# Vision-transformer tower on one core: a quarter of the corner weighting goes from VectorE to ScalarE, and its weights from PSUM to SBUF

## The chip, the core and the metric

One core of a Trainium2 chip runs the whole program. Its engines are TensorE (PE), VectorE (DVE), ScalarE (ACT), GpSimd (POOL) and SyncE (SP); each takes its instructions in its own order, and they wait for each other by semaphores. SBUF is the memory that all of them read and write; PSUM is the smaller one (eight banks of 2 KB for each of 128 partitions) into which TensorE writes and from which VectorE and ScalarE read. The metric is the device time of one execution in microseconds, here the median of three.

## The reference

Input are 32 images of 64 channels and 128 x 128 pixels. Three stages follow each other:

```python
# 1. deformable attention over a 32 x 32 grid of queries, 8 heads
q_feat  = bilinear_sample(feature_map, ref)                 # 4 corners, weighted
queries = q_feat @ W_q.T
h   = gelu(layer_norm(q_feat @ W_o1 + b_o1, ln_g, ln_b))
off = (h @ W_o2 + b_o2).reshape(B, Nq, NHEAD, 2) * 4.0
sampled = bilinear_sample(feature_map, ref + off * scale)   # 8 points per query, 4 corners each
k, v = sampled @ W_k.T, sampled @ W_v.T
out = softmax over the 8 points of (q . k / sqrt(8)), applied to v, head by head
# 2. h = h + an RWKV mixer (a running max and two running sums over 1025 tokens) and its FFN
# 3. h = h + a mixture of 32 experts, one expert chosen per token
```

The sampling in stage 1 is what matters here. For every query and head, the four corner pixels around a point (64 channels each) are multiplied by four weights, (1-wx)(1-wy), wx(1-wy), (1-wx)wy and wx wy, and added.

## The kernel before

The kernel works on pairs of images. One iteration samples the pair `it`, runs stage 2 on it and stage 3 on the pair before, and prepares the sampling points of the next pair. An iteration has 16 tiles (8 per image) of 128 queries, and 32 slots; tile n stands at slot 2n. Every engine runs through the same slots, and tables (`SCHEDULE`, `VECTOR_AT`, `SCALAR_AT`) say which other work it does in which slot. The order on each engine is therefore written out, and is the same in every iteration; iterations 2 to 14 run in a hardware loop.

A tile of the sampling goes this way:

- GpSimd (L444 to L456) issues 8 indirect gathers per tile, one per head: each of 128 partitions fetches 256 floats (four corners of 64 channels) at an address from `index`, in SBUF. They go into one of four ring slots of `gathered`. Before tile n it waits until tile n - 4 has been weighed.
- VectorE, `weigh` (L1014 to L1025): waits until the tile's gathers have landed and tile n - 2 has been transposed, then multiplies `gathered` by `mix`, each weight repeated over 64 channels. There are two instructions of 1024 elements per partition, one for the even heads (e = 0) and one for the odd ones (e = 1). `mix` lies in a PSUM bank of its own; it is written by `commit_points` once per image.
- TensorE, `sample` (L509 to L519): 16 transposes of `weighed` into `points_ps`, one PSUM bank; four of them, one per corner, add into the same place, and so add up the corners. It waits for the weighing and until the previous tile has been copied out.
- ScalarE, `copy_points` (L704): copies `points_ps` to `sampled_t`.
- TensorE, `project` (L521), for every two tiles: keys and values into `kv_ps`.
- VectorE `score` (slot 4m + 5), ScalarE `exponentials`, VectorE `attend` (slot 4m + 7): the attention of two tiles.

The rest of VectorE's work, from L950 to L1186, is that of the other stages: multiplications, reductions and scans of 128 to 2048 elements per partition. Those that the prediction names are L950 (the fixed grid's corners by their weights `s_sb`), L1116 (`mixed_exponent`), L1121 (`mixed`) and L1074 (`mix_input`); all their inputs are in SBUF. On ScalarE, slot 27 holds the last evictions `up1.2` and `up1.3` of the FFN's hidden rows (L772, L777), which TensorE's down product (L579) needs, and VectorE's `add_ffn` (L1146) takes that product.

Of the kernel before, what the change touches and what calls it, by code (L numbers as in the profile page):

```python
# [107 lines left out]
    "update": 11, "output": 15, "mixed_log": 15, "mixed_quotient": 16, "gate": 22,  # L108
}

ROUND = float(2 ** 23)
GELU_CUBE = 0.044715

def work_uses(schedule, parts):

# [38 lines left out]
def vit_kernel(nc, pixels, grid, cls, weights, vectors, consts, shape_vectors, out):  # L154
# [41 lines left out]
    with ExitStack() as ctx:  # L196
        def sb(name, shape, dt=F32):
            return ctx.enter_context(nc.sbuf_tensor(name, shape, dt))
# [36 lines left out]
        sides = sb("sides", [P, 2, TILES * HEADS, 2])  # L235
        corner = sb("corner", [P, TILES * HEADS, 2])
        queries = sb("queries", [P, 2, TILES, C])
        index = sb("index", [P, 2, TILES * HEADS], I32)

        h0 = sb("h0", [P, NQ])  # L240
# [22 lines left out]
        sel_stage = moe_hidden[:, 0:2, :].rearrange("p a (s n) -> p (a s) n", n=P)  # L263


        points_ps = ctx.enter_context(nc.psum_tensor("points_ps", [P, 512], F32))
        mix = ctx.enter_context(nc.psum_tensor("mix", [P, 2, TILES, HEADS, 4], F32))
        kv_ps = ctx.enter_context(nc.psum_tensor("kv_ps", [P, 4, 512], F32))
        work_ps = ctx.enter_context(nc.psum_tensor("work_ps", [P, 2, 512], F32))

# [26 lines left out]
        gelu_ready = signal("gelu_ready", 2)  # L297
        index_ready = signal("index_ready", 2)
        mix_ready = signal("mix_ready", 2)
        queries_ready = signal("queries_ready", 2)  # L300
        bank_full = [signal(f"bank_full{k}") for k in range(2)]
        bank_read = [signal(f"bank_read{k}") for k in range(2)]
# [76 lines left out]
        def samples_in(it):  # L379
            return not isinstance(it, int) or it < pairs  # L380
# [58 lines left out]
        @block.gpsimd  # L439
        def _(pool):  # L440
            def iteration(it):
                if not samples_in(it):
                    return
                for n in range(PAIR_TILES):  # L444
                    if n % TILES == 0:
                        pool.wait_ge(index_ready.sem, index_ready.at(it, n // TILES + 1))

                    pool.wait_ge(weighted.sem, weighted.at(it, n - RING + 1))  # L448

                    pool.sem_inc(tiles_started.sem, 1)  # L450
                    for k in range(HEADS):
                        at = (n % TILES) * HEADS + k
                        pool.indirect_dma_start(  # L453
                            gathered[:, n % RING, k * PATCH:(k + 1) * PATCH], None, pixels,
                            bass.IndirectOffsetOnAxis(ap=index[:, n // TILES, at:at + 1], axis=0),
                        ).then_inc(slot_gathered[n % RING].sem, 16)  # L456

            all_iterations(pool, iteration)
# [3 lines left out]
        def _(pe):  # L462
# [46 lines left out]
            def sample(it, n):  # L509

                pe.wait_ge(weighted.sem, weighted.at(it, n + 1))
                pe.wait_ge(points_copied.sem, points_copied.at(it, n))
                for j in range(HEADS // 2):
                    for q in range(4):
                        at = (4 * j + q) * 2 * C
                        mm = pe.matmul(points_ps[:, j * P:(j + 1) * P],  # L516
                                       weighed[:, n % 2, at:at + 2 * C], ident, is_transpose=True,
                                       start=(q == 0), stop=(q == 3))
                mm.then_inc(points_full.sem, 1)  # L519
# [127 lines left out]
        def _(act):  # L647
# [51 lines left out]
            def commit_queries(it, b):  # L699

                act.wait_ge(scores_ready.sem, scores_ready.at(it - 1, TILES // 2 * (b + 1)))
                act.activation(queries[:, b, :, :], qo_tmp[:, :, 0:C], ACT.Copy).then_inc(queries_ready.sem, 1)

            def copy_points(it, n):  # L704
                act.wait_ge(points_full.sem, points_full.at(it, n + 1))
                act.wait_ge(kv_full.sem, kv_full.at(it, 2 * (n - 2) + 2))
                act.activation(sampled_t[:, n % 2, :, :].rearrange("p j n -> p (j n)"),  # L707
                               points_ps[:, :], ACT.Copy).then_inc(points_copied.sem, 1)

            def exponentials(it, m):  # L710
                act.wait_ge(scores_ready.sem, scores_ready.at(it, m + 1))
# [129 lines left out]
            def iteration(it):  # L841
                parts = parts_of(it)
                scalar_at = LAST_SCALAR_AT if is_last(it) else SCALAR_AT
                for j in range(SLOTS):
                    if j % 4 == 2:
                        if j >= 4 and samples_in(it):
                            exponentials(it, j // 4 - 1)
                        elif j < 4 and 1 in parts and not (isinstance(it, int) and it == 0):
                            exponentials(it - 1, TILES - 1)
# [44 lines left out]
        def _(dve):  # L894
# [119 lines left out]
            def weigh(it, n):  # L1014

                b, t, s = n // TILES, n % TILES, n % RING
                dve.wait_ge(slot_gathered[s].sem, slot_gathered[s].at(it, (n // RING + 1) * HEADS * 16))
                dve.wait_ge(mix_ready.sem, mix_ready.at(it, b + 1))
                dve.wait_ge(points_full.sem, points_full.at(it, n - 1))
                g, to = corners_of(s), weighed_of(n)  # L1020
                wt = mix[:, b, t, :, :].rearrange("p (j e) q -> p j e q", e=2)
                for e in range(2):
                    ins = dve.tensor_tensor(to[:, :, :, e, :], g[:, :, e, :, :],  # L1023
                                            wt[:, :, e, :].unsqueeze(3).broadcast_to([P, HEADS // 2, 4, C]), ALU.mult)
                ins.then_inc(weighted.sem, 1)  # L1025

            kv = kv_ps[:, :, :].rearrange("p a (k n) -> p (a k) n", k=4)
# [343 lines left out]
```

## Time and profile before

| | before |
|---|---|
| median of 3 runs | 2956.49 us (2955.99 to 2959.09) |
| profiled execution | 2956.49 us, span 2954.7 us |
| TensorE busy | 2293.1 us (78%), 12472 matmuls |
| VectorE busy | 2360.6 us (80%) |
| ScalarE busy | 1344.3 us (45%) |
| GpSimd busy | 2128.8 us (72%) |
| granted TensorE clock, mean | 0.909 |
| DMA | 315.25 MB, mean 107 GB/s |

The span goes from the first to the last instruction of the core. Busy time counts when an engine works, not whether anyone waits for it. The chain of waits goes the other way: it starts at the last instruction and steps back to whatever released each one. In the timeline a row is a start in us, a duration in us, the engine, the line of the kernel, the operation and its tiles; "x2" joins two equal instructions that follow each other, with their joint duration, and the bracket has the idle time ahead of it and what ended it. Two instructions of VectorE in a row may overlap by some 0.08 us in the records.

### The profile page before, as it was taken

What the parts mean: (1) busy time and instruction counts of PE and PEld (TensorE: products, weight loads), DVE (VectorE), ACT (ScalarE), POOL (GpSimd) and SP (SyncE); (2) the same over time, 40 slices, a digit from 0 to 9 for tenths busy, and PEclk for the clock granted to TensorE, in tenths of its full rate; (3) what the DMA queues carried; (4) which work ended last, traced back from release to release, by engine and by line L of the source; (5) the groups of instructions that cost most, each with busy time, mean ns of one, the idle gap of its engine ahead of it and who ended that gap; (6) DMA issues with size and microseconds to landing.
All of it is one profiled execution on the core that took longest, in us unless ns stands there. A gap on an engine that the chain in (4) does not pass through costs nothing.

```text
span 2954.7 us, 38794 instructions
## 1 busy us (share of the span) xinstructions
PE 2293.1 (78%) x12472; PEld 1451.3 (49%) x12472; DVE 2360.6 (80%) x3121; ACT 1344.3 (45%) x2326; POOL 2128.8 (72%) x2052
## 2 busy tenths in 40 slices
PE   3568778787877878787787878778787887878787
PEld 3445555554555545554554545555554555545433
DVE  4878888788888878888888888888788888878641
ACT  2335444453544445354444535444453544445363
POOL 3777777777777777777777777777777777777500
PEclk7789999898989989899998999999899989989999
DMA  4333333434333343433334343333434333333300
GB/s 138 107 118 115 109 116 93 123 107 123 114 116 117 91 123 107 123 114 115 117 91 125 107 123 113 116 118 91 122 108 123 113 115 118 93 108 94 90 0 15
DMA packets 139148, 315.25 MB, mean 107 GB/s; under 512 B 68896, under 2 KB 69152, under 8 KB 134816
## 3 DMA queue, kind: packets, MB, share of 16 engines
q0 software_dynamic: 98304, 268.57, 31.2%
q1 hardware_dynamic: 40736, 45.58, 4.8%
q14 instruction: 81, 0.66, 0.1%
q8 instruction: 27, 0.44, 0.1%
HBM read 305.62 MB, written 8.40 MB: 106 GB/s over the span
## 4 chain that ended last, share of the span: by engine, by line
POOL 68%; issue 22%; PE 4%; DVE 4%; ACT 1%; DMA 1%; POOLq 0%; SPq 0%; DVEq 0%; ACTq 0%
POOL gathered L453 68%; DVE weighed L1023 1%; PE work_ps L609 1%; PE work_ps L468 1%; PE work_ps L616 1%; DMA gathered<-pixels,index 0%; PE points_ps L516 0%; DMA s_sb<-shape_vectors 0%; PE work_ps L579 0%; DVE state_p L1096 0%; PE work_ps L610 0%; POOLq L448 0%; DVE products L1051 0%; DVE scores L1038 0%; DVE products L1035 0%
## 5 line engine op out<-in xcount | busy, mean ns | idle before, releaser
L453 POOL DMA_INDIRECT gathered<-pixels,index x2048 | 2128.6, 1039 | 660.4 <-issue 621.3
L516 PE MATMUL points_ps<-c_sb,weighed 128*128 128x128 f32 x4096 | 590.5, 306 | 369.8 <-DVE weighed L1023 369.4
L1023 DVE TENSOR_TENSOR weighed<-gathered,mix 128x1024 f32<-128x1024 f32 x512 | 601.1, 1215 | 344.8 <-DMA gathered<-pixels,index 298.6
L516 PEld LDWEIGHTS points_ps<-c_sb,weighed 128*128 128x128 f32 x4096 | 540.3, 160 | 474.3 <-DVE weighed L1023 426.1
L707 ACT ACTIVATE sampled_t<-points_ps 128x512 f32<-128x512 f32 x256 | 153.0, 598 | 826.4 <-PE points_ps L516 825.6
L468 PE MATMUL work_ps<-hn,w_sb 128*128 128x512 f32 x544 | 287.8, 659 | 64.3 <-DVE hn L1075 37.6
L609 PE MATMUL work_ps<-nm,w_sb 128*128 128x512 f32 x544 | 296.3, 628 | 47.5 <-DVE xm L1186 46.1
L530 PEld LDWEIGHTS kv_ps<-w_sb,sampled_t 64*128 64x128 f32 x4096 | 240.2, 189 | 66.9 <-DVE products L1051 33.0
L530 PE MATMUL kv_ps<-w_sb,sampled_t 64*128 64x128 f32 x4096 | 264.8, 279 | 8.0 <-DVE products L1051 7.4
L835 ACT ACTIVATE moe_hidden<-work_ps,v_sb 128x512 f32<-128x512 f32 x272 | 186.6, 687 | 181.4 <-PE work_ps L610 181.4
L1058 DVE TENSOR_REDUCE scores<-products 128x128 f32<-128x1024 f32 x128 | 246.2, 1924 | 0.0
L616 PE MATMUL work_ps<-moe_hidden,w_sb 128*128 128x512 f32 x544 | 241.0, 596 | 0.0
L579 PE MATMUL work_ps<-wide,w_sb 128*128 128x512 f32 x272 | 158.0, 737 | 69.5 <-DVE rs L1146 69.5
L468 PEld LDWEIGHTS work_ps<-hn,w_sb 128*128 128x128 f32 x544 | 100.1, 208 | 183.3 <-issue 53.8
L616 PEld LDWEIGHTS work_ps<-moe_hidden,w_sb 128*128 128x128 f32 x544 | 104.2, 192 | 132.0 <-issue 132.0
L609 PEld LDWEIGHTS work_ps<-nm,w_sb 128*128 128x128 f32 x544 | 93.5, 197 | 142.4 <-DVE xm L1186 57.9
L1038 DVE TENSOR_REDUCE scores<-products 128x128 f32<-128x1024 f32 x128 | 156.1, 1220 | 4.4
L1051 DVE TENSOR_TENSOR products<-kv_ps,probs 128x1024 f32<-128x1024 f32 x128 | 155.7, 1216 | 2.1 <-ACT probs L712 2.1
L1035 DVE TENSOR_TENSOR products<-kv_ps,queries 128x1024 f32<-128x1024 f32 x128 | 155.5, 1215 | 0.0
L579 PEld LDWEIGHTS work_ps<-wide,w_sb 128*128 128x128 f32 x272 | 62.6, 242 | 142.7 <-issue 132.2
L772 ACT ACTIVATE wide<-work_ps,fold 128x512 f32<-128x512 f32 x136 | 91.2, 685 | 49.5 <-PE work_ps L468 49.3
L610 PE MATMUL work_ps<-others_t,sel_sb 128*128 128x512 bf16 x272 | 106.8, 393 | 0.0
(166 smaller groups left out, 3037.8 us busy)
## 6 DMA issues: line engine op xcount, KB each, us to landing
grid_px<-grid SPq DMA_DIRECT2D x32, 1024.0 KB
gathered<-pixels,index POOLq DMA_INDIRECT x2048
out<-rm SPq DMA_DIRECT2D x32, 256.0 KB
w_sb<-weights SPq DMA_DIRECT2D x1, 2176.0 KB, 7.8
moe_hidden<-consts SPq DMA_DIRECT2D x1, 512.0 KB, 8.4
attended<-cls SPq DMA_DIRECT2D x1, 512.0 KB, 11.8
c_sb<-consts SPq DMA_DIRECT2D x1, 192.0 KB, 8.3
s_sb<-shape_vectors SPq DMA_DIRECT2D x1, 96.0 KB, 8.2
```

The costliest lines, as they stand in the source:

```text
L453: pool.indirect_dma_start(gathered[:, n % RING, k * PATCH:(k + 1) * PATCH], None, pixels, bass.IndirectOffsetOnAxis(ap=index[:, n // TILES ...
L468: pe.matmul(bank, lhsT, rhs, start=True, stop=True).then_inc(filled_now, 1)
L516: mm = pe.matmul(points_ps[:, j * P:(j + 1) * P], weighed[:, n % 2, at:at + 2 * C], ident, is_transpose=True, start=(q == 0), stop=(q == 3))
L530: mm = pe.matmul(kv_ps[:, 2 * (n % 2) + e, j * P:(j + 1) * P], sampled_t[rows, n % 2, j, :], w_sb[rows, W_KV, :], start=True, stop=True)
L579: mm = pe.matmul(bank, w(W_DN + k), hidden[:, 4 * h + k, :], start=(k == 0), stop=(k == 3))
L609: pe.matmul(bank, w(W_MU + k), nm[:, cols(h)], start=True, stop=False)
L616: mm = pe.matmul(bank, w(W_MD + k), moe_hidden[:, k, :], start=False, stop=(k == 2 * BLOCKS - 1))
L835: act.activation(moe_hidden[:, k, :], bank, ACT.Relu, bias=v_sb[:, at:at + 1]).then_inc(done, 1)
L1023: ins = dve.tensor_tensor(to[:, :, :, e, :], g[:, :, e, :, :], wt[:, :, e, :].unsqueeze(3).broadcast_to([P, HEADS // 2, 4, C]), ALU.mult)
L1038: step(dve.tensor_reduce(scores[:, :, :, :].rearrange("p t k h -> p (t k h)"), products[:, :, :, :].rearrange("p t k (h d) -> p (t k h) d" ...
L1051: dve.tensor_tensor(products[:, :, :, :].rearrange("p t k (h d) -> p (t k) h d", h=HEADS), kv[:, :, C:2 * C].rearrange("p k (h d) -> p k h ...
L1058: mark(dve.tensor_reduce(scores[:, :, :, :].rearrange("p t k h -> p t (k h)"), products[:, :, :, :].rearrange("p t k c -> p t c k"), AX_X, ...
```

## The change

Four things change together. `mix` moves from PSUM to SBUF. The bank that this frees makes `points_ps` two banks, used in turn, so that TensorE waits for the copy of tile n - 2 instead of n - 1. Of the odd heads' four corners (e = 1), VectorE keeps two (`VECTOR_CORNERS`): its second instruction shrinks from 1024 to 512 elements. The other two corners of the odd heads go to ScalarE, as 8 activations of 64 elements per tile with the weight as the scale (`weigh_corners`), in slot max(2n - 3, 0). TensorE's transposes and GpSimd's reuse of a ring slot wait for both engines, by a new semaphore `corners_weighed`.

```diff
--- before.py
+++ after.py
@@ -108,8 +108,12 @@
     "update": 11, "output": 15, "mixed_log": 15, "mixed_quotient": 16, "gate": 22,
 }
 
+WEIGH_AHEAD = 3
 ROUND = float(2 ** 23)
 GELU_CUBE = 0.044715
+
+VECTOR_CORNERS = 2
+
 
 def work_uses(schedule, parts):
 
@@ -235,6 +239,7 @@
         sides = sb("sides", [P, 2, TILES * HEADS, 2])
         corner = sb("corner", [P, TILES * HEADS, 2])
         queries = sb("queries", [P, 2, TILES, C])
+        mix = sb("mix", [P, 2, TILES, HEADS, 4])
         index = sb("index", [P, 2, TILES * HEADS], I32)
 
         h0 = sb("h0", [P, NQ])
@@ -263,8 +268,7 @@
         sel_stage = moe_hidden[:, 0:2, :].rearrange("p a (s n) -> p (a s) n", n=P)
 
 
-        points_ps = ctx.enter_context(nc.psum_tensor("points_ps", [P, 512], F32))
-        mix = ctx.enter_context(nc.psum_tensor("mix", [P, 2, TILES, HEADS, 4], F32))
+        points_ps = ctx.enter_context(nc.psum_tensor("points_ps", [P, 2, 512], F32))
         kv_ps = ctx.enter_context(nc.psum_tensor("kv_ps", [P, 4, 512], F32))
         work_ps = ctx.enter_context(nc.psum_tensor("work_ps", [P, 2, 512], F32))
 
@@ -297,6 +301,7 @@
         gelu_ready = signal("gelu_ready", 2)
         index_ready = signal("index_ready", 2)
         mix_ready = signal("mix_ready", 2)
+        corners_weighed = signal("corners_weighed", PAIR_TILES)
         queries_ready = signal("queries_ready", 2)
         bank_full = [signal(f"bank_full{k}") for k in range(2)]
         bank_read = [signal(f"bank_read{k}") for k in range(2)]
@@ -446,6 +451,7 @@
                         pool.wait_ge(index_ready.sem, index_ready.at(it, n // TILES + 1))
 
                     pool.wait_ge(weighted.sem, weighted.at(it, n - RING + 1))
+                    pool.wait_ge(corners_weighed.sem, corners_weighed.at(it, n - RING + 1))
 
                     pool.sem_inc(tiles_started.sem, 1)
                     for k in range(HEADS):
@@ -509,11 +515,12 @@
             def sample(it, n):
 
                 pe.wait_ge(weighted.sem, weighted.at(it, n + 1))
-                pe.wait_ge(points_copied.sem, points_copied.at(it, n))
+                pe.wait_ge(corners_weighed.sem, corners_weighed.at(it, n + 1))
+                pe.wait_ge(points_copied.sem, points_copied.at(it, n - 1))
                 for j in range(HEADS // 2):
                     for q in range(4):
                         at = (4 * j + q) * 2 * C
-                        mm = pe.matmul(points_ps[:, j * P:(j + 1) * P],
+                        mm = pe.matmul(points_ps[:, n % 2, j * P:(j + 1) * P],
                                        weighed[:, n % 2, at:at + 2 * C], ident, is_transpose=True,
                                        start=(q == 0), stop=(q == 3))
                 mm.then_inc(points_full.sem, 1)
@@ -701,11 +708,24 @@
                 act.wait_ge(scores_ready.sem, scores_ready.at(it - 1, TILES // 2 * (b + 1)))
                 act.activation(queries[:, b, :, :], qo_tmp[:, :, 0:C], ACT.Copy).then_inc(queries_ready.sem, 1)
 
+            def weigh_corners(it, n):
+
+                b, t, s = n // TILES, n % TILES, n % RING
+                act.wait_ge(mix_ready.sem, mix_ready.at(it, b + 1))
+                act.wait_ge(slot_gathered[s].sem, slot_gathered[s].at(it, (n // RING + 1) * HEADS * 16))
+                act.wait_ge(points_full.sem, points_full.at(it, n - 1))
+                g, to = corners_of(s), weighed_of(n)
+                for j in range(HEADS // 2):
+                    for q in range(VECTOR_CORNERS, 4):
+                        wt = mix[:, b, t, 2 * j + 1, q:q + 1]
+                        ins = act.activation(to[:, j, q, 1, :], g[:, j, 1, q, :], ACT.Copy, scale=wt)
+                ins.then_inc(corners_weighed.sem, 1)
+
             def copy_points(it, n):
                 act.wait_ge(points_full.sem, points_full.at(it, n + 1))
                 act.wait_ge(kv_full.sem, kv_full.at(it, 2 * (n - 2) + 2))
                 act.activation(sampled_t[:, n % 2, :, :].rearrange("p j n -> p (j n)"),
-                               points_ps[:, :], ACT.Copy).then_inc(points_copied.sem, 1)
+                               points_ps[:, n % 2, :], ACT.Copy).then_inc(points_copied.sem, 1)
 
             def exponentials(it, m):
                 act.wait_ge(scores_ready.sem, scores_ready.at(it, m + 1))
@@ -842,6 +862,10 @@
                 parts = parts_of(it)
                 scalar_at = LAST_SCALAR_AT if is_last(it) else SCALAR_AT
                 for j in range(SLOTS):
+                    for n in range(PAIR_TILES):
+                        if samples_in(it) and j == max(2 * n - WEIGH_AHEAD, 0):
+                            weigh_corners(it, n)
+
                     if j % 4 == 2:
                         if j >= 4 and samples_in(it):
                             exponentials(it, j // 4 - 1)
@@ -1019,9 +1043,10 @@
                 dve.wait_ge(points_full.sem, points_full.at(it, n - 1))
                 g, to = corners_of(s), weighed_of(n)
                 wt = mix[:, b, t, :, :].rearrange("p (j e) q -> p j e q", e=2)
-                for e in range(2):
-                    ins = dve.tensor_tensor(to[:, :, :, e, :], g[:, :, e, :, :],
-                                            wt[:, :, e, :].unsqueeze(3).broadcast_to([P, HEADS // 2, 4, C]), ALU.mult)
+                for e, own in ((0, 4), (1, VECTOR_CORNERS)):
+                    ins = dve.tensor_tensor(to[:, :, 0:own, e, :], g[:, :, e, 0:own, :],
+                                            wt[:, :, e, 0:own].unsqueeze(3).broadcast_to([P, HEADS // 2, own, C]),
+                                            ALU.mult)
                 ins.then_inc(weighted.sem, 1)
 
             kv = kv_ps[:, :, :].rearrange("p a (k n) -> p (a k) n", k=4)
```

On ScalarE, in iteration 0, around the slots 12 to 16. Before:

```order
L707 ACTIVATE sampled_t<-points_ps 128x512 [waits kv_full,points_full]
L712 ACTIVATE probs<-scores 128x128 [waits scores_ready]
L707 ACTIVATE sampled_t<-points_ps 128x512 [waits kv_full,points_full]
L683 ACTIVATE hid_t<-work_ps 128x128 [waits bank_full0]
L807 ACTIVATE hn<-hn 128x1024 [waits quotient_log_arg]
L811 ACTIVATE hn<-hn 128x1024 [waits quotient_exp_arg]
L707 ACTIVATE sampled_t<-points_ps 128x512 [waits kv_full,points_full]
```

The same stretch now; L721 are the new activations, L727 is the copy of the points, L827 and L831 are the logarithm and the exponential of `mixed_log` and `mixed_quotient`:

```order
L727 ACTIVATE sampled_t<-points_ps 128x512 [waits kv_full,points_full]
L721 ACTIVATE weighed<-gathered,mix 128x64 [waits points_full,slot_gathered0,mix_ready]
L721 ACTIVATE weighed<-gathered,mix 128x64 x7
L732 ACTIVATE probs<-scores 128x128 [waits scores_ready]
L727 ACTIVATE sampled_t<-points_ps 128x512 [waits kv_full,points_full]
L690 ACTIVATE hid_t<-work_ps 128x128 [waits bank_full0]
L827 ACTIVATE hn<-hn 128x1024 [waits quotient_log_arg]
L831 ACTIVATE hn<-hn 128x1024 [waits quotient_exp_arg]
L721 ACTIVATE weighed<-gathered,mix 128x64 [waits points_full,slot_gathered1,mix_ready]
L721 ACTIVATE weighed<-gathered,mix 128x64 x7
L727 ACTIVATE sampled_t<-points_ps 128x512 [waits kv_full,points_full]
```

Ahead of each copy of the points there now stands the weighting of the following tile, with a wait for that tile's gathers (`slot_gathered`).

On VectorE, at the start of iteration 0, before:

```order
L1023 TENSOR_TENSOR weighed<-gathered,mix 128x16x64 [waits points_full,mix_ready,slot_gathered1]
L1023 TENSOR_TENSOR weighed<-gathered,mix 128x16x64
L950 TENSOR_TENSOR grid_px<-grid_px,s_sb 128x2048 [waits grid_loaded]
L952 TENSOR_TENSOR grid_px<-grid_px 128x8x128 [waits vector_steps]
L1023 TENSOR_TENSOR weighed<-gathered,mix 128x16x64 [waits points_full,mix_ready,slot_gathered2]
L1023 TENSOR_TENSOR weighed<-gathered,mix 128x16x64
```

And now, with L1047 for the weighing and L974 and L976 for the grid's corners:

```order
L1047 TENSOR_TENSOR weighed<-gathered,mix 128x16x64 [waits points_full,mix_ready,slot_gathered1]
L1047 TENSOR_TENSOR weighed<-gathered,mix 128x4x2x64
L974 TENSOR_TENSOR grid_px<-grid_px,s_sb 128x2048 [waits grid_loaded]
L976 TENSOR_TENSOR grid_px<-grid_px 128x8x128 [waits vector_steps]
L1047 TENSOR_TENSOR weighed<-gathered,mix 128x16x64 [waits points_full,mix_ready,slot_gathered2]
L1047 TENSOR_TENSOR weighed<-gathered,mix 128x4x2x64
```

Nothing changes its place on VectorE; the second instruction of each tile has half the elements, and `mix` is in SBUF in both.

## Rows read from the trace of the kernel before

**Rows 1.** The page: busy time of each engine, and the chain of waits.

```profile
PE 2293.1 (78%) x12472; PEld 1451.3 (49%) x12472; DVE 2360.6 (80%) x3121; ACT 1344.3 (45%) x2326; POOL 2128.8 (72%) x2052
...
POOL 68%; issue 22%; PE 4%; DVE 4%; ACT 1%; DMA 1%; POOLq 0%; SPq 0%; DVEq 0%; ACTq 0%
```

**Rows 2.** The page's costliest group: busy us, mean ns | idle before, by what.

```profile
L453 POOL DMA_INDIRECT gathered<-pixels,index x2048 | 2128.6, 1039 | 660.4 <-issue 621.3
```

**Rows 3.** The waits: us in total, times, longest.

```profile
DVE weighed L1023 <- DMA gathered<-pixels,index: 298.6, 125, 5.4
...
POOL gathered L453 <- DVE weighed L1023: 2.4, 8, 0.3
```

**Rows 4.** Windows of gathers and tail: length, busy PE, PEld, DVE, ACT, POOL, clock.

```profile
37.00:2789.50 2752.50, 2151.84 (x12051) 1386.32 (x12052) 2286.32 (x3002) 1257.00 (x2183) 2128.63 (x2048) 0.91 0.38 112
2789.50:2955.00 165.50, 130.97 (x379) 55.75 (x378) 60.06 (x72) 81.01 (x129) 0.00 (x0) 0.95 0.03 8
```

**Rows 5.** Timeline of GpSimd around 1350 us.

```profile
1347.13 1.59 POOL L453 DMA_INDIRECT gathered<-pixels,index  x1 [0.30 <-issue]
1349.02 0.95 POOL L453 DMA_INDIRECT gathered<-pixels,index  x1 [0.30 <-issue]
1350.28 1.85 POOL L453 DMA_INDIRECT gathered<-pixels,index  x1 [0.30 <-issue]
```

**Rows 6.** Timeline of VectorE in the same stretch.

```profile
1346.68 1.23 DVE L1116 TENSOR_TENSOR hn<-hn,relu_r 128x1024 f32<-128x1024 f32 x1
1347.82 2.35 DVE L1023 TENSOR_TENSOR weighed<-gathered,mix 128x1024 f32<-128x1024 f32 x2
1350.08 1.22 DVE L1121 TENSOR_TENSOR wide<-wide,hn 128x1024 f32<-128x1024 f32 x1
```

**Rows 7.** Timelines of both around 1441 us.

```profile
1440.20 2.30 DVE L950 TENSOR_TENSOR grid_px<-grid_px,s_sb 128x2048 f32<-128x2048 f32 x1
...
1440.18 0.95 POOL L453 DMA_INDIRECT gathered<-pixels,index  x1 [0.30 <-issue]
1441.43 1.89 POOL L453 DMA_INDIRECT gathered<-pixels,index  x1 [0.30 <-issue]
```

**Rows 8.** Groups by form: three on VectorE, two on ScalarE.

```profile
L1023 DVE TENSOR_TENSOR weighed<-gathered,mix 128x1024 f32<-128x1024 f32 x512 | 601.1, 1215 | 344.8 <-DMA gathered<-pixels,index 298.6 <-issue 31.7 <-DVE image_base L1011 13.8
...
L1074 DVE TENSOR_TENSOR x<-xc,rs 128x512 f32<-128x512 f32 x34 | 23.3, 684 | 1.5 <-ACT rs L758 1.5
...
L683 ACT ACTIVATE hid_t<-work_ps 128x128 f32<-128x128 f32 x32 | 8.6, 269 | 4.4 <-PE work_ps L504 4.4
L691 ACT ACTIVATE feat_r<-feat_r 128x8 f32<-128x8 f32 x32 | 6.7, 208 | 1.0
```

**Rows 9.** Timelines: two weighings, and the gathers that start next.

```profile
1449.05 2.35 DVE L1023 TENSOR_TENSOR weighed<-gathered,mix 128x1024 f32<-128x1024 f32 x2 [0.32 <-DMA gathered<-pixels,index]
...
1449.90 0.95 POOL L453 DMA_INDIRECT gathered<-pixels,index  x1 [0.30 <-issue]
...
1479.34 2.35 DVE L1023 TENSOR_TENSOR weighed<-gathered,mix 128x1024 f32<-128x1024 f32 x2 [1.50 <-DMA gathered<-pixels,index]
...
1480.24 0.95 POOL L453 DMA_INDIRECT gathered<-pixels,index  x1 [0.31 <-issue]
```

**Rows 10.** Timelines: a tile's last gather, weighing, next gather into its slot.

```profile
1497.66 1.73 POOL L453 DMA_INDIRECT gathered<-pixels,index  x1 [0.30 <-issue]
...
1503.81 2.34 DVE L1023 TENSOR_TENSOR weighed<-gathered,mix 128x1024 f32<-128x1024 f32 x2
...
1535.77 0.95 POOL L453 DMA_INDIRECT gathered<-pixels,index  x1 [0.30 <-issue]
```

**Rows 11.** Timelines of VectorE and TensorE after the last gather has landed.

```profile
2791.33 2.35 DVE L1023 TENSOR_TENSOR weighed<-gathered,mix 128x1024 f32<-128x1024 f32 x2 [4.60 <-DMA gathered<-pixels,index]
2793.60 0.69 DVE L1146 TENSOR_TENSOR rs<-work_ps,rs 128x512 f32<-128x512 f32 x1
...
2785.46 7.03 PE L579 MATMUL work_ps<-wide,w_sb 128*128 128x512 f32 x16
```

## The prediction, made before the changed kernel was run

> **What bounds the kernel now.** I read the page first: its busy shares and its chain of waits [rows 1]. VectorE is the busiest engine by the clock (80%), but the chain that ended last is not VectorE's: 68% of it is GpSimd's gather and 22% is "issue", time in which nothing that the profile shows was waited for. So the second view was the gather's group on the page [rows 2]: 2048 gathers of 1039 ns, and 621.3 us of "issue" before them, 0.30 us each. The waits [rows 3] say the rest: GpSimd waited 2.4 us in all for VectorE's weighing. The reader is to see that GpSimd runs without a stop: all 2048 gathers lie in the window from 37.0 to 2789.5 us [rows 4], and 2128.6 us of gathers with 621.3 us of gaps are 2749.9 of its 2752.5 us. 165 us of tail follow without a gather. PE, VectorE and ScalarE are all bound to this stream, and VectorE's idle time before its weighing is 298.6 us in 125 waits for a gather's DMA [rows 3]. Making VectorE's work shorter buys nothing as long as this holds: the count of gathers is the same.
>
> The third view decides the case. An undisturbed gather takes 0.95 us, and with its gap there is one every 1.25 us. 2048 x 0.947 us would be 1939 us; the group has 2128.6. Some 189 us are therefore stretched gathers, and the timeline tells what stretches them [rows 5, 6]. L1116 (both inputs in SBUF, 1.23 us) runs 1346.68 to 1347.91; the gather that starts at 1347.13 takes 1.59 us. L1121 (both in SBUF) runs 1350.08 to 1351.30; the gather at 1350.28 takes 1.85 us. Between them L1023 weighs two tile halves, from 1347.82 to 1350.17, and the gather that starts in the middle of it, at 1349.02, takes 0.95 us. L1023 has one input in PSUM: `mix`. From the two stretched ones a rule can be read off: a gather that starts while such an instruction runs goes on as if it had started 0.13 us before that instruction's end (1.59 - 0.95 = 0.64 = 1347.91 - 0.13 - 1347.13 within 0.01; 1.85 - 0.95 = 0.90 = 1351.30 - 0.13 - 1350.28 within 0.01). It is asked for at the gather's start alone: L950, which starts at 1440.20, does nothing to the gather of 1440.18 (0.95), and stretches the next, of 1441.43, to 1.89 [rows 7]. L950 multiplies by weights that are repeated over 64 channels (an operand with stride zero), as L1023 does; so that form does hold a gather.
>
> **The change part by part.** *`mix` to SBUF.* The bank is given to the second half of `points_ps`, and every weighing of VectorE now has two SBUF inputs. This is the term that counts. A tile is weighed by two instructions: 1024 elements (1.215 us, the same as now) and 512 elements (0.684 us, L1074's row, [rows 8]); the second starts 2.35 - 1.215 = 1.135 us after the first. Counted from the first one's start, gathers are held until 1.215 - 0.13 = 1.085, and then from 1.135 until 1.135 + 0.684 - 0.13 = 1.69. What it costs depends on where the next gather start falls:
> - Where VectorE waited for the DMA, the start of the weighing has a fixed place in the beat of the gathers. In [rows 9] L1023 starts at 1449.05 and 1479.34, the next gathers at 1449.90 and 1480.24: 1.085 - 0.85 = 0.235 us and 1.085 - 0.90 = 0.185 us. I take 0.21 us.
> - Where VectorE comes late from other work, any place is possible. With L1023 at 1347.82 the gather of 1349.02 would miss the first instruction and be held by the second: 1.69 - 1.20 = 0.49 us [rows 5, 6]. The mean over all places in a beat of 1.25 us is 1.085^2 / 2 / 1.25 = 0.47 us, and 0.165 us of the beat falls to the second instruction, on average 0.52 us: 0.07. Together 0.54 us.
> A gather held by the first instruction puts the next start at 2.33, behind the second: a tile pays once. If every tile were of the first kind, the sum is 256 x 0.21 = 54 us; if every tile were of the second, 256 x 0.54 = 138 us. Now 125 of 256 wait for the DMA [rows 3]. With 0.53 us less work per tile (1.215 - 0.684), and a beat that gets longer, VectorE waits for it more often. I take two thirds of one and one third of the other: 0.67 x 0.21 + 0.33 x 0.54 = 0.32 us, 256 x 0.32 = **82 us**, and keep both ends.
>
> The Trainium skill, page "SBUF — State Buffer", section "Who interferes with whom", says that a VectorE instruction with two SBUF inputs contends with a GpSimd instruction that reads SBUF, and one with at most one SBUF input does not; by that rule the added cost has the same sign, and the rows of L1116 and L1023 above bear out both halves. The same section also holds something against this forecast; it stands with the rivals.
>
> *A quarter of the weights to ScalarE.* VectorE sheds 256 x 0.53 = 136 us. It is off the chain, so I count it as nothing on the path. ScalarE gets 8 instructions of 64 elements per tile, 2048 in all. The nearest rows are 8 elements at 208 ns and 128 elements at 269 ns [rows 8]; I take 0.24 us, so 1.9 us per tile and about 490 us in all (425 to 550). ScalarE is at 45% and goes to about 61%. Per tile it ends at the same time as VectorE's 1.82 us, so PE's transposes start neither earlier nor later by more than 0.5 us: hidden by the gather stream.
>
> *ScalarE's order.* `weigh_corners(n)` stands in slot 2n - 3, and waits for the landing of tile n. Behind it in the queue are `copy_points(n - 1)` and all that ScalarE does in slots 2n - 3 to 2n - 1; PE's `project` and VectorE's `score` wait for those. Until now these could be done a tile earlier. They can now be up to one tile (2752.5 / 256 = 10.75 us) later. What takes this up is the ring of four slots: the weighing of the tile whose last gather started at 1497.66 ends at 1506.15, and its slot is wanted only at 1535.77, 29.6 us later [rows 10]. So I count nothing. When VectorE gets late, the gather has already landed and ScalarE's new wait is over when it comes: the delay does not add up.
>
> *The second bank for `points_ps`* lets PE transpose tile n before tile n - 1 is copied. The wait that it removes isn't the one that PE stands in (that is for the weighing, which itself waits for the gathers [rows 3]): nothing. *The added wait of GpSimd*, once per tile, is for work done some 30 us before [rows 10]; the gap before a tile's first gather is the same 0.30 us as the others (at 1535.77), with a wait in it already. I take nothing, at most 0.03 us x 256 = 8 us.
>
> *The tail.* After the last landing VectorE weighs (2791.33) and goes straight on to `add_ffn` (2793.60) [rows 11], since PE's down product had begun at 2785.46. Its hidden rows come from ScalarE's slot 27, where they now stand behind the last tile's corners: 1.9 us, then two evictions (0.69 each) and the first square before PE can begin. That makes `add_ffn` up to 5 us later and shortens the weighing by 0.5. I take **+4 us** (0 to 8).
>
> **Sum**, against the profiled execution: span 2954.7 + 82 + 4 = 3040.7 us; its time was 1.8 us over its span and is also the median of the runs, so **3042 us**, 2.9% slower.
>
> **The rivals.**
> *No hold: the weighing doesn't stop gathers.* The point is whether a gather that starts inside the weighing is stretched. For it: so far none of L1023's is. Against it: it is PSUM that makes it so, and L950, L1116 and L1121 of the same kind all hold. Then only the tail counts: 2956.5 + 4 = 2960, or 2956 if the tail is hidden; this is no change, and a little of it is faster. The Trainium skill, in the section named above, reports a probe in which a `tensor_tensor` did not stall DMA, and infers that writing descriptors needs only the write interface. By that the time would stay at about 2960 us; the trace disagrees with 1.85 us against 0.95 for the gather under L1121.
> *The ring runs out.* ScalarE gets to `weigh_corners(9)` only behind the logarithm and the exponential that wait for VectorE's sums; if it comes some 30 us later than VectorE's weighing does now, GpSimd stands. Against it are the 29.6 us of [rows 10] and ScalarE's idle half. If it loses one tile of 10.75 us in each of 16 image pairs, that is 172 us: 3042 + 172 = 3214 us.
> *VectorE never catches up.* It idles before `score` (PE's projection is later now) instead of before the weighing, and nearly all weighings fall in the second kind: 2956.5 + 138 + 4 = 3099 us. *All in the first kind:* 2956.5 + 54 + 4 = 3014 us. Both are ends of my own case.
>
> **How the numbers follow.** The hold, with a cost between the two kinds: 0.87, of which 0.12 for values close to either end. No hold: 0.05. Ring: 0.08. The likeliest one's time is 3042. The range reaches from 3003 (all of the first kind, tail at zero, and landings a little nearer to a gather's start than those shown) to 3095; it leaves out the no-hold case, the ring and a little above. A measurement of this kernel can't tell less than about 0.2% (6 us) from no change: faster by more 0.01, within it 0.04, slower 0.95.
>
> **What would show it.** Right: GpSimd's gather group grows from 2128.6 us to about 2210 (mean 1.08 us), its waits for weighing stay near zero, and gathers that start inside the first weighing instruction end about 1.08 us after that one's start; VectorE's busy time falls by about 136 us, the span grows all the same; ScalarE shows 2048 instructions of 0.21 to 0.27 us; GpSimd still leads the chain. Wrong: gathers of 0.95 us inside the weighing (no hold); idle time of GpSimd that VectorE's or ScalarE's weighing ends (ring); a tail over 175 us.

## The result: 4.4% slower, and all but 4 us of it in the stream of gathers

The changed kernel takes 3085.74 us (3080.95 to 3089.96, four runs) against 2956.24 us (median of four): 1.0436 of the time before, with a 95% interval of 1.0419 to 1.0455. Forecast were 3042 us, with a range from 3003 to 3095. The profiled execution took 3082.99 us, its span is 3081.2 us: 126.5 us more than before.

The page of the changed kernel, busy time and the chain, and the gather's group (L459 is now what L453 was):

```profile
PE 2330.3 (76%) x12438; PEld 1475.8 (48%) x12472; DVE 2234.0 (73%) x3121; ACT 1807.7 (59%) x4374; POOL 2250.6 (73%) x2052
...
POOL 67%; issue 21%; PE 5%; ACT 4%; DMA 1%; DVE 1%; POOLq 1%; SPq 0%; ACTq 0%; DVEq 0%
...
L459 POOL DMA_INDIRECT gathered<-pixels,index x2048 | 2250.4, 1099 | 660.8 <-issue 619.9
```

VectorE lost 126.6 us of work and ScalarE took on 463 us. GpSimd issues the same 2048 gathers, and its group grew from 2128.6 us [rows 2] to 2250.4 us, by 121.8. Its gaps did not grow. The windows put a border to it; columns are as in [rows 4]:

```profile
37.00:2911.70 2874.70, 2181.31 (x11983) 1405.75 (x12015) 2155.66 (x2996) 1714.43 (x4216) 2250.44 (x2048) 0.90 0.36 107
2911.70:3082.00 170.30, 138.65 (x418) 60.84 (x418) 64.40 (x79) 86.99 (x145) 0.00 (x0) 0.95 0.03 7
```

The last gather ended at 2789.5 us before and ends at 2911.7 now: 122.2 us. From there to the end of the span it was 165.2 us and is 169.5: 4.3 us. Together 126.5.

The timeline shows the hold where it was forecast. GpSimd and VectorE of the changed kernel, two weighings (L1047; "x2" is the one of 1024 and the one of 512 elements) and the gathers that start in them:

```profile
1411.36 1.82 DVE L1047 TENSOR_TENSOR weighed<-gathered,mix 128x1024 f32<-128x1024 f32 x2
...
1423.61 1.82 DVE L1047 TENSOR_TENSOR weighed<-gathered,mix 128x1024 f32<-128x1024 f32 x2
```

```profile
1412.57 1.43 POOL L459 DMA_INDIRECT gathered<-pixels,index  x1 [0.30 <-issue]
...
1424.32 1.33 POOL L459 DMA_INDIRECT gathered<-pixels,index  x1 [0.30 <-issue]
```

The gather at 1424.32 falls into the first instruction: 1423.61 + 1.085 - 1424.32 = 0.375 us, and it takes 1.33 instead of 0.95. The one at 1412.57 starts 1.21 us after the weighing, in its second instruction, which ends at 1413.18: 1413.18 - 0.13 - 1412.57 = 0.48, and it takes 1.43. Before, the gather that started inside a weighing took 0.95 [rows 5, 6]. Added up over the whole timeline, 263 gathers start inside a weighing, and are together 129 us longer than undisturbed ones: 0.50 us for each of 256 tiles. The holds by VectorE's other instructions are 182 us, where they were 189.

What was not forecast is VectorE's longest wait of the changed kernel (us in total, times, longest):

```profile
DVE products L1076 <- ACT probs L732: 405.6, 87, 11.0
```

Its 125 waits for a gather's DMA before the weighing [rows 3] are gone (two are left, 11.5 us). It waits before `attend` instead, for the probabilities. So its weighings start at many places in the beat of the gathers: the next gather follows the start of a weighing at once or as much as 1.25 us later.

### The profile page after: what moved, and what is told of

Same layout as the page of the kernel before. It is cut to its first block, busy times and chain, and to the rows that moved or that the text cites. A ratio compares the mean times of both kernels' runs of the same rounds, so it can differ in the third digit from the quotient of the medians.

```text
span 3081.2 us, 41161 instructions
## 1 busy us (share of the span) xinstructions
PE 2330.3 (76%) x12438; PEld 1475.8 (48%) x12472; DVE 2234.0 (73%) x3121; ACT 1807.7 (59%) x4374; POOL 2250.6 (73%) x2052
## 4 chain that ended last, share of the span: by engine, by line
POOL 67%; issue 21%; PE 5%; ACT 4%; DMA 1%; DVE 1%; POOLq 1%; SPq 0%; ACTq 0%; DVEq 0%
POOL gathered L459 67%; PE work_ps L474 1%; ACT weighed L721 1%; DMA gathered<-pixels,index 1%; PE work_ps L616 1%; PE work_ps L623 1%; PE points_ps L523 0%; PE work_ps L586 0%; POOLq L456 0%; DMA s_sb<-shape_vectors 0%; ACT rs L742 0%; PE work_ps L629 0%; ACT rs L739 0%; POOLq L453 0%; PE work_ps L617 0%
## 5 line engine op out<-in xcount | busy, mean ns | idle before, releaser
L459 POOL DMA_INDIRECT gathered<-pixels,index x2048 | 2250.4, 1099 | 660.8 <-issue 619.9
L721 ACT ACTIVATE weighed<-gathered,mix 128x64 f32<-128x64 f32 x2048 | 515.4, 335 | 542.3 <-DMA gathered<-pixels,index 308.4
L523 PE MATMUL points_ps<-c_sb,weighed 128*128 128x128 f32 x4096 | 587.5, 306 | 165.2 <-DVE weighed L1047 152.1
L1047 DVE TENSOR_TENSOR weighed<-gathered,mix 128x1024 f32<-128x1024 f32 (+1 forms) x512 | 466.7, 952 | 45.3 <-issue 32.0
L1076 DVE TENSOR_TENSOR products<-kv_ps,probs 128x1024 f32<-128x1024 f32 x128 | 156.3, 1221 | 405.6 <-ACT probs L732 405.6
L474 PE MATMUL work_ps<-hn,w_sb 128*128 128x512 f32 x544 | 294.1, 663 | 136.5 <-ACT wide L792 83.0
L727 ACT ACTIVATE sampled_t<-points_ps 128x512 f32<-128x512 f32 x256 | 152.0, 594 | 380.0 <-PE points_ps L523 379.6
L616 PE MATMUL work_ps<-nm,w_sb 128*128 128x512 f32 x544 | 303.2, 641 | 58.4 <-ACT moe_hidden L855 50.0
L537 PEld LDWEIGHTS kv_ps<-w_sb,sampled_t 64*128 64x128 f32 x4096 | 253.0, 197 | 89.1 <-issue 44.5
L537 PE MATMUL kv_ps<-w_sb,sampled_t 64*128 64x128 f32 x4096 | 278.0, 288 | 22.1 <-DVE products L1076 22.1
L1083 DVE TENSOR_REDUCE scores<-products 128x128 f32<-128x1024 f32 x128 | 245.3, 1916 | 0.0
L586 PE MATMUL work_ps<-wide,w_sb 128*128 128x512 f32 x272 | 126.2, 608 | 9.7 <-DVE rs L1171 9.6
L474 PE MATMUL work_ps<-rs,c_sb 128*128 128x512 f32 x136 | 83.2, 721 | 36.3 <-ACT rs L748 35.8
L629 PE MATMUL work_ps<-c_sb,xm 128*128 128x128 f32 x136 | 29.1, 351 | 92.6 <-ACT qo_tmp L685 65.2
```

What stands on the lines that cost most here:

```text
L459: pool.indirect_dma_start(gathered[:, n % RING, k * PATCH:(k + 1) * PATCH], None, pixels, bass.IndirectOffsetOnAxis(ap=index[:, n // TILES ...
L474: pe.matmul(bank, lhsT, rhs, start=True, stop=True).then_inc(filled_now, 1)
L523: mm = pe.matmul(points_ps[:, n % 2, j * P:(j + 1) * P], weighed[:, n % 2, at:at + 2 * C], ident, is_transpose=True, start=(q == 0), stop= ...
L537: mm = pe.matmul(kv_ps[:, 2 * (n % 2) + e, j * P:(j + 1) * P], sampled_t[rows, n % 2, j, :], w_sb[rows, W_KV, :], start=True, stop=True)
L616: pe.matmul(bank, w(W_MU + k), nm[:, cols(h)], start=True, stop=False)
L721: ins = act.activation(to[:, j, q, 1, :], g[:, j, 1, q, :], ACT.Copy, scale=wt)
```

## Experiments

The theory: a gather that starts while VectorE runs an instruction with two SBUF inputs is held until shortly before that instruction's end, and the weighing has become such an instruction. The rival: ScalarE's new work and waits cost the time. Within the theory a second question is open: why 129 us and not 82.

**1. `mix` in SBUF alone.** The kernel before, with

```diff
-        mix = ctx.enter_context(nc.psum_tensor("mix", [P, 2, TILES, HEADS, 4], F32))
+        mix = sb("mix", [P, 2, TILES, HEADS, 4])
```

> The kernel before, with mix in SBUF instead of PSUM and nothing else. Theory (a gather that starts while a VectorE instruction with two SBUF inputs runs is held until 0.13 us before its end): both weighing instructions now hold. 125 tiles of the kind that waits for the DMA at 0.21 us and 131 late ones at 0.61 us (1.085^2 / 2 / 1.25 = 0.47, and 0.132 of the beat held by the full-size second one for 1.05 us on average) give 106 us: about 3062 us, 3035 to 3090, all of it in GpSimd's gather group. Rival (the 129 us come from ScalarE's new place in the order, not from the hold): 2956 us, no gather stretched inside the weighing.

Measured: 3066.8 us, 1.0372 of before (1.0353 to 1.0391). Its gather group and VectorE's wait:

```profile
L453 POOL DMA_INDIRECT gathered<-pixels,index x2048 | 2242.6, 1095 | 660.9 <-issue 622.4
...
DVE weighed L1023 <- DMA gathered<-pixels,index: 408.9, 155, 6.8
```

One line of allocation, with no work moved, costs 114 us in the gather group. 98 us of it are gathers that start inside a weighing (expected 106). The rest came elsewhere: L950, which follows a weighing closely, held gathers for 64 us instead of 41, since a gather released from the weighing starts its successor in another place. And VectorE does wait for the DMA, 155 times: here ScalarE's queue is as it was.

**2. The split without the hold.** The changed kernel with VectorE's weights in PSUM and `points_ps` in one bank again. ScalarE's weights get a tile of their own in SBUF, which one more small instruction of VectorE writes per image:

```diff
-        points_ps = ctx.enter_context(nc.psum_tensor("points_ps", [P, 2, 512], F32))
+        points_ps = ctx.enter_context(nc.psum_tensor("points_ps", [P, 512], F32))
+        mix = ctx.enter_context(nc.psum_tensor("mix", [P, 2, TILES, HEADS, 4], F32))
-        mix = sb("mix", [P, 2, TILES, HEADS, 4])
+        mix_act = sb("mix_act", [P, 2, TILES, HEADS, 2])
...
-                        wt = mix[:, b, t, 2 * j + 1, q:q + 1]
+                        wt = mix_act[:, b, t, 2 * j + 1, q - 2:q - 1]
```

> The changed kernel with VectorE's weights back in PSUM (ScalarE's quarter of the weights has its own copy in SBUF, points_ps is one bank again); the split of the work and ScalarE's order are those of the change. Theory: no hold, so the gather group is as before, and what is left is the tail: 2956 + 4 = 2960 us (2950 to 2966). Rival (ScalarE's order or GpSimd's added wait costs the time): about 3085 us, with idle time of GpSimd or of the engines behind it.

Measured: 2969.5 us, 1.0049 of before (1.0031 to 1.0067). The hold is gone, and with it all but 14 us:

```profile
L460 POOL DMA_INDIRECT gathered<-pixels,index x2048 | 2135.6, 1043 | 660.8 <-issue 617.5
...
DVE products L1081 <- ACT probs L733: 282.3, 84, 10.8
```

Not one gather inside a weighing is longer than 0.95 us in the timeline. The span is 14.1 us longer than before: 7.0 us in the gather group, from VectorE's other instructions which now meet gathers elsewhere, and 6.7 us in the tail (171.9 after 165.2). I had expected the tail alone, and the time lies 3.5 us above the expected range. VectorE waits for the probabilities here too, and that costs nothing.

**3. ScalarE's corners in slot 2n.** Only this changes in the changed kernel:

```diff
-WEIGH_AHEAD = 3
+WEIGH_AHEAD = 0
```

> The changed kernel with WEIGH_AHEAD = 0: ScalarE's corners of tile n stand in slot 2n instead of 2n - 3. In the changed kernel VectorE waits 405.6 us for the probabilities before attend and never for the DMA before the weighing, so all weighings are of the late kind (129 us / 256 = 0.50 us each). Theory (the late kind comes from ScalarE's early wait for the next tile's gathers, behind which the exponentials stand): with that wait gone, VectorE waits for the DMA again in over 100 tiles, the hold falls to about 0.32 us per tile and the time to about 3042 us (3015 to 3060). Rival (the phase of the weighing has another cause, such as PE's later projection): 3075 to 3095 us, and still no waits for the DMA.

Measured: 3396.7 us, 1.1486 of before (1.1463 to 1.1509). Both expectations missed, by over 300 us. GpSimd stands, which it did in no other kernel here. The waits of GpSimd and the longest one of ScalarE, then one place from the timelines where GpSimd stands:

```profile
POOL gathered L459 <- issue: 738.3, 2028, 8.7
POOL gathered L459 <- DVE index L1026: 269.8, 17, 35.9
...
ACT sampled_t L727 <- PE points_ps L523: 914.8, 254, 7.3
...
877.86 2.02 ACT L721 ACTIVATE weighed<-gathered,mix 128x64 f32<-128x64 f32 x8
...
880.66 0.95 POOL L459 DMA_INDIRECT gathered<-pixels,index  x1 [8.67 <-issue]
```

In slot 2n ScalarE now weighs a tile's corners and has the same tile's copy next. The transposes that the copy needs cannot begin before those corners, so ScalarE stands on 254 of 256 tiles, 3.6 us each. Everything behind it slips, and GpSimd comes to stand in two places. Before tile 8 of a pair it waits for the index of the second image: 269.8 us in 17 waits, of which one, 35.9 us, is the start. Before tile 6 it waits for its ring slot, which ScalarE's corners of tile 2 must leave first: those of 877.86 end at 879.88, and the gather starts at 880.66. Such gaps are called "issue" in the waits; those before the first gather of tile 6 add up to 111 us. VectorE had weighed this tile 2 by 870.52. What each of the two costs is read from the waits alone; no run separates them. On the late weighings the run settles nothing: five of them wait for the DMA, and their holds are 119 us. It does show what the place three slots ahead is for.

**4. The exponentials ahead of the corners.**

```diff
+                    if j % 4 == 1:
+                        if j >= 4 and samples_in(it):
+                            exponentials(it, j // 4 - 1)
...
                     for n in range(PAIR_TILES):
                         if samples_in(it) and j == max(2 * n - WEIGH_AHEAD, 0):
                             weigh_corners(it, n)
-                    if j % 4 == 2:
-                        if j >= 4 and samples_in(it):
-                            exponentials(it, j // 4 - 1)
```

> The changed kernel with ScalarE's exponentials of two tiles one slot earlier, ahead of the corners of the tile 2m + 4 instead of behind them; all else as changed. Theory (attend waits because the exponentials stand behind a wait for that tile's gathers): VectorE's 405.6 us of waits for the probabilities before attend nearly vanish, VectorE waits for the DMA before the weighing of even tiles (100 or more waits), time about 3045 us (3020 to 3065). Rival (another piece of ScalarE's queue makes VectorE late): the waits move to another line of VectorE, no waits for the DMA, 3075 to 3095 us.

Measured: 3081.4 us, 1.0426 of before (1.0409 to 1.0444): no gain over the change. The waits for the probabilities did vanish, and others took their place:

```profile
DVE rs L1171 <- PE work_ps L586: 140.2, 18, 12.2
DVE products L1060 <- PE kv_ps L537: 102.9, 25, 7.6
```

The rival of this run came out, but for 16 waits for the DMA where it said none: it is not the exponentials alone. That the cause is the wait ahead of them in ScalarE's queue, whatever stands behind it, is the reading that run 5 tests.

**5. The same work on ScalarE, without its wait for the gathers.** ScalarE multiplies a constant tile instead of the gathered pixels. This kernel leaves the odd heads' last two corners out of the samples, and so does not compute the reference:

```diff
-                act.wait_ge(slot_gathered[s].sem, slot_gathered[s].at(it, (n // RING + 1) * HEADS * 16))
...
-                        ins = act.activation(to[:, j, q, 1, :], g[:, j, 1, q, :], ACT.Copy, scale=wt)
+                        ins = act.activation(to[:, j, q, 1, :], c_sb[:, C_MEAN, 0:C], ACT.Copy, scale=wt)
```

> The changed kernel, but ScalarE's corners multiply a constant tile that was loaded at the start instead of the gathered pixels, so they wait for no gathers; the odd heads' last two corners are therefore left out of the samples. Count, size and place of ScalarE's instructions are those of the change. Theory (the wait for the next tile's gathers in ScalarE's queue makes VectorE late, so that each weighing falls on a gather): VectorE waits for the DMA again before 110 to 160 tiles, the weighing's hold falls from 129 to 75-95 us, and the time to about 3040 us (3025 to 3055). Rival (2.0 us more work per tile on ScalarE makes VectorE late, with or without the wait): fewer than 40 waits for the DMA, hold near 129 us, 3075 to 3090 us.

Measured: 3033.8 us, 1.0242 of before (1.0224 to 1.0259), 6 us from the expected 3040. The gather group, and VectorE's waits:

```profile
L459 POOL DMA_INDIRECT gathered<-pixels,index x2048 | 2204.3, 1076 | 660.3 <-issue 623.6
...
DVE weighed L1046 <- DMA gathered<-pixels,index: 472.9, 160, 6.9
```

160 weighings wait for the DMA again, and the wait for the probabilities fell from 405.6 to 5.9 us. After those 160, the next gather is 0.20 us longer on average (the forecast took 0.21); after the other weighings it is 0.42. All gathers inside weighings are 71 us longer instead of 129. This settles the size: with ScalarE's wait out of the queue and its 2.0 us of work per tile still in it, the hold is 0.28 us per tile, close to the 0.32 forecast.

**6. One bank for `points_ps`**, as before, with `mix` still in SBUF.

```diff
-                pe.wait_ge(points_copied.sem, points_copied.at(it, n - 1))
+                pe.wait_ge(points_copied.sem, points_copied.at(it, n))
...
-                        mm = pe.matmul(points_ps[:, n % 2, j * P:(j + 1) * P],
+                        mm = pe.matmul(points_ps[:, j * P:(j + 1) * P],
```

> The changed kernel with points_ps as one bank again (the transposes wait for the copy of the tile before); mix stays in SBUF, so the freed bank lies idle. Theory (the second bank is off the chain): within 0.3% of the changed kernel, 3077 to 3094 us. Rival (it hides part of ScalarE's delay): with one bank PE stands longer and the tail grows, over 3100 us.

Measured: 3087.5 us, 1.0425 of before (1.0408 to 1.0442); the changed kernel has 1.0436 (1.0419 to 1.0455). The second bank, for which `mix` gave up its place in PSUM, brings nothing that can be measured.

**7. More operands into PSUM.** Without ScalarE's quarter, the weights of run 2 need only three quarters of their bank. Two small operands fit into the rest. They are copied there once at the start, and four small instructions per image now write the weights. The bank is called `small_ps`:

```diff
+        grid_w = small_ps[:, 384:416]
+        decay_ps = small_ps[:, 416:417]
...
-                wt = s_sb[:, S_GW:S_GW + 4 * TILES].unsqueeze(2).broadcast_to([P, 4 * TILES, C])
+                wt = grid_w.unsqueeze(2).broadcast_to([P, 4 * TILES, C])
...
-                step(dve.tensor_tensor_scan(state_o[:, 1:NQ + 1], decay[:, 0:1].broadcast_to([P, NQ]), xc[:, :],
+                step(dve.tensor_tensor_scan(state_o[:, 1:NQ + 1], decay_ps.broadcast_to([P, NQ]), xc[:, :],
```

> e2_split_psum (VectorE's weights in PSUM, 2969.5 us) with the space that ScalarE's quarter leaves in that bank used for two more operands: the fixed grid's weights of the 2048-element product (it holds gathers for 47.5 us in e2_split_psum) and the decay column that the first scan takes as its first input (21.1 us). Theory: both holds go, 68 us; some of it comes back where later instructions meet the gathers in another phase: about 2905 us (2890 to 2925), faster than both kernels. Rival (the scan still holds by its other inputs in SBUF): 2969.5 - 47.5 = 2922 us, and the scan's share stays.

Measured: 2919.8 us, 0.9861 of before (0.9844 to 0.9877): faster than both kernels. The 2048-element product of the grid and the gathers of its stretch, first in run 2, then here:

```profile
1382.00 2.28 DVE L975 TENSOR_TENSOR grid_px<-grid_px,s_sb 128x2048 f32<-128x2048 f32 x1
...
1382.30 2.80 POOL L460 DMA_INDIRECT gathered<-pixels,index  x1 [0.30 <-issue]
```

```profile
1351.21 2.28 DVE L981 TENSOR_TENSOR grid_px<-grid_px,small_ps 128x2048 f32<-128x2048 f32 x1
1353.52 1.22 DVE L983 TENSOR_TENSOR grid_px<-grid_px 128x1024 f32<-128x1024 f32 x1
...
1352.00 0.95 POOL L464 DMA_INDIRECT gathered<-pixels,index  x1 [0.30 <-issue]
...
1354.50 1.06 POOL L464 DMA_INDIRECT gathered<-pixels,index  x1 [0.30 <-issue]
```

The same 2.28 us of VectorE hold a gather for 1.85 us with the weights in SBUF, and pass over the one of 1352.00 with the weights in PSUM. The next instruction, L983, has both inputs in SBUF and catches the gather of 1354.50 (1354.74 - 0.13 - 1354.50 = 0.11 us). The 32 gathers that start inside the scan (L1118) are not held either; the time of the rival, 2922 us, would not have told this. The group fell from 2135.6 to 2085.8 us, by 50 where 68 us of holds were to go:

```profile
L464 POOL DMA_INDIRECT gathered<-pixels,index x2048 | 2085.8, 1018 | 660.2 <-issue 618.1
```

L983 alone took back 17 us, which it did not cost while it stood in the shadow of L975's hold: in run 2 the same instruction (L977) held gathers for 0.2 us in all.

**8. Four corner instructions on ScalarE instead of eight.** Run 7 with

```diff
-VECTOR_CORNERS = 2
+VECTOR_CORNERS = 3
```

and a third weight column of the odd heads in the bank.

> e6_psum_weights with VECTOR_CORNERS = 3: ScalarE has 4 corner instructions per tile instead of 8, VectorE 768 elements instead of 512 in the second instruction, with the weights in PSUM. Theory (with the weights in PSUM the length of VectorE's weighing costs nothing, and ScalarE's wait for the gathers, which is the same, sets the tail): within 5 us of e6_psum_weights. Rival (ScalarE's 1 us less per tile shortens the tail and the chain behind the last gather): 5 to 10 us faster than e6_psum_weights.

Measured: 2917.3 us, 0.9839 of before (0.9819 to 0.9859). Its interval overlaps that of run 7, and the two can't be told apart, as the theory had it. Its gather group is 2087.9 us. VectorE's second weighing grew from 679 to 946 ns without a cost that shows.

## Why the prediction was right, and where its size was off

The time fell into the range near its upper end, since the range kept most of the case of late weighings. The likeliest time, 3042 us, was 44 us too low: the span was to grow by 86 us and grew by 126.5.

- *What bounds the kernel.* Right. GpSimd had no idle time beyond its gaps and its start in either kernel, and VectorE's 126.6 us less work (forecast 136) bought nothing.
- *The hold.* Right in its mechanism, both parts: run 1 makes it with one line, run 2 takes it away. The probe in the Trainium skill (page "SBUF — State Buffer", section "Who interferes with whom") in which a `tensor_tensor` did not stall DMA, the reason given for the rival "no hold", is not what this kernel shows: 1.43 and 1.33 us for gathers that took 0.95 with the weights in PSUM.
- *The prices of the two kinds of weighing*, 0.21 and 0.54 us. Close: 0.20 us after a wait for the DMA in run 5, and 0.50 us per tile in the changed kernel, where nearly all are late.
- *The share of the two kinds.* This is the step that failed. "... and a beat that gets longer, VectorE waits for it more often. I take two thirds of one and one third of the other" gave 82 us; there are two waits for the DMA left, and the hold is 129 us. I reasoned from VectorE's load, and had in the same text the wait that undid it: `weigh_corners(n)` ahead of what VectorE waits for. I asked only whether the ring of four slots takes up that delay. It does (GpSimd waits for ScalarE's corners 12 times, 3.7 us in all), but VectorE then has its idle time before `attend` instead of before the weighing, and each weighing falls wherever it falls. The rival "VectorE never catches up" said 3099 us for this, and shared a chance of 0.12 with its opposite; it named `score` as the place of the idle time, and the waits show `attend`. Run 5 shows that the wait in the queue is the cause; run 4 shows that it isn't the exponentials alone.
- *The split on ScalarE.* 2.0 us per tile against 1.9 forecast; 463 us of added busy time against 490. The recorded 335 ns of one instruction lie outside the 0.21 to 0.27 us that were named as a sign, since the records overlap. The split and its order cost 14 us without the hold (run 2), where I had put 4 us.
- *The tail.* 4.3 us against 4, and by the path named: `add_ffn` starts 8.3 us after the end of the last gather (2919.99 after 2911.70), before 4.1. In run 2 it was 6.7.
- *The second bank, the added wait of GpSimd.* Nothing, as forecast (run 6; gaps of 619.9 us against 621.3).
- *The ring.* It did not run out in the changed kernel. Run 3 shows the rival's mechanism in another order: the wait for ScalarE's corners before tile 6 costs GpSimd 111 us, and the late index, which the prediction did not name, 234 us.

## What to carry to other kernels

Where GpSimd's indirect gathers are the chain, count what VectorE does to them before counting what it does itself: in the timeline a stretched gather names the instruction that held it. An operand moved from PSUM to SBUF can cost more than the work that the move saves, and one small repeated operand moved to PSUM can free a gather at no cost. When work with a wait for the newest data goes into another engine's queue, follow each engine that waits for what stands behind it, even where a deep ring hides the delay: the idle time it had moves elsewhere, and with it the moment at which its instructions fall on others.

## What the hardware showed

- A gather is held only by what VectorE runs at the gather's start, and until 0.13 us before the recorded end of that instruction, whatever its length: 1.85 us more for a 2.28 us product, 0.11 for one that was nearly over. The exception are the three scans with two SBUF inputs (L1083, L1093 and L1096 in the kernel before), which let go 0.19 us before their recorded end. VectorE is hardly slower for it (1222 ns against 1215).
- One PSUM input among two frees the gather. That holds for products and for the scan with its first input in PSUM and its second in SBUF (run 7: its 21 us of holds went to none). Length alone does not hold: in the kernel before, none of the 174 gathers that start inside the reduction L1058 (one input, in SBUF, 1.92 us) is stretched.
- A held gather moves all that follow it. Taking one hold away lets the next instruction hold instead (L983, 17 us), and adding one made L950's dearer by 23 us (run 1). So in run 7 three quarters of the holds taken away were saved.
- ScalarE's 64-element activations are recorded at 335 ns each but follow each other every 0.24 us; eight take 2.0 us.
